# Seven block products of a pair of tiles in place of eight, for 728 of the 1092 product columns

## The diff under test

Two tiles that follow each other form a pair. For the banks of columns 0 to 363 and 364 to 727, the pair's product is taken as a 2 by 2 block product: blocks A11, A12 (first tile, the two halves of the contraction of 1024) and A21, A22 (second tile), and B11, B12, B21, B22 of the weights (two halves of the contraction by two banks of columns). It is computed with seven block products in Winograd's form of Strassen's algorithm: P1, P6, P2, P5, P7, P3, P4, each of 4 chunks of the contraction times 3 passes. For it, GpSimd makes four sums of blocks of the transposed input (S1 to S4) for each pair and four of the weights (T1 to T4) once; ScalarE and VectorE split these into high and low parts too; ScalarE copies P1 out of PSUM (`snapshot`), and VectorE makes five sums of products (`add`). Some of these sums are taken in PSUM, by letting a product accumulate on another. The third bank (the last 296 output columns, 64 of A, 4 of the gate) keeps its two whole products, C1 and C2. The first pair is computed with whole products for all of its six banks (C1, C2, Z11, Z22, Z12, Z21), since the weights and T1 to T4 are still being made.

With it come a new order of work in all queues, a pair as the unit of the loop (7 turns of two pairs), one routing step for both tiles of a pair, the residual added in place in the tile of x, one store for each tile with waits on it, two buffers of the transposed input in place of four, and rows of the mixing bias fetched for each pair by a DMA from a DRAM tensor.

The core of the diff:

```diff
+A11, A12, A21, A22, S1, S2, S3, S4 = range(8)
+B11, B21, B22, T1, T3, T2, T4 = range(7)
+
+C1, C2, Z11, Z22, Z12, Z21 = range(1, 7)
+PIECES = 6
+
+PC1, PC2, P1, P6, P2, P5, P7, P3, P4 = range(1, 10)
+PRODUCTS = 9
+
+SU2, SV, S22, S12, S21 = range(1, 6)
+SUMS = 5
...
+        TILE = {C1: 0, C2: 1, Z11: 0, Z22: 1, Z12: 0, Z21: 1}
+        OBANK = {C1: 0, C2: 1, Z11: 2, Z22: 0, Z12: 1, Z21: 2}
+        COLS = {C1: slice(FULL, O), C2: slice(FULL, O), Z11: slice(0, CB), Z21: slice(0, CB),
+                Z12: slice(CB, FULL), Z22: slice(CB, FULL)}
+
+        Z_FIRST = {C1: r0, C2: r1, Z11: pa, Z22: pb, Z12: r0, Z21: r1}
+        Z_LATER = {C1: r0, C2: r1, Z11: pa, Z22: sv[:, :], Z12: sx[:, :], Z21: su[:, :]}
...
+            def t_sum(n, h, first, second):
+                ks = slice(2 * h, 2 * h + 2)
+                nc.gpsimd.tensor_tensor(wb_raw[:, n, ks, :], wb_raw[:, first, ks, :], wb_raw[:, second, ks, :],
+                                        ALU.subtract).then_inc(s_tsum, 1)
+
+            def s_sums(i, j):
+
+                def free(n):
+                    pool.wait_ge(s_z, Z12 if is_pair(i, j, 1) else product(i, j - 1, n))
+
+                for t in range(2):
+                    pool.wait_ge(s_raw_in[t], count(i, j, 16, 16))
+                free(P5)
+                nc.gpsimd.tensor_tensor(s_raw[:, S1 - 4, :], raw[:, 1, 0:HB], raw[:, 1, HB:H],
+                                        ALU.add).then_inc(s_ssum, 1)
+                pool.wait_ge(s_ssum, count(i, j, 4, -3))
+                nc.gpsimd.tensor_tensor(s_raw[:, S2 - 4, :], s_raw[:, S1 - 4, :], raw[:, 0, 0:HB],
+                                        ALU.subtract).then_inc(s_ssum, 1)
+                free(P7)
+                nc.gpsimd.tensor_tensor(s_raw[:, S3 - 4, :], raw[:, 0, 0:HB], raw[:, 1, 0:HB],
+                                        ALU.subtract).then_inc(s_ssum, 1)
+                free(P3)
+                pool.wait_ge(s_ssum, count(i, j, 4, -2))
+                nc.gpsimd.tensor_tensor(s_raw[:, S4 - 4, :], raw[:, 0, HB:H], s_raw[:, S2 - 4, :],
+                                        ALU.subtract).then_inc(s_ssum, 1)
...
+            def a_hi(i, j, n):
+
+                t, h = (n - A11) // 2, (n - A11) % 2
+                act.wait_ge(s_raw_in[t], count(i, j, 16, 16))
+                if is_pair(i, j, 1):
+                    act.wait_ge(s_z, (Z12, Z21)[t])
+                else:
+                    act.wait_ge(s_z, product(i, j - 1, {A11: P1, A12: P2, A21: PC2, A22: P4}[n]))
+                nc.scalar.activation(xh[:, n, :], raw[:, t, h * HB:(h + 1) * HB], ACT.Copy).then_inc(s_ah, 1)
...
+            def snapshot(i, j):
+                act.wait_ge(s_z, product(i, j, P1))
+                act.wait_ge(s_zl, count(i, j, PIECES, 0))
+                nc.scalar.activation(su[:, :], pa, ACT.Copy).then_inc(s_snap, 1)
...
+            def add(i, j, n):
+
+                dve.wait_ge(s_z, product(i, j, {SU2: P6, SV: P5, S22: P7, S12: P3, S21: P4}[n]))
+                if n == SU2:
+                    dve.wait_ge(s_snap, count(i, j, 1, 0))
+                else:
+                    dve.wait_ge(s_sum, total(i, j, n - 1))
+                to, of, bank = {SU2: (su, su, pb), SV: (sv, su, r0), S22: (sv, sv, r1),
+                                S12: (sx, su, r0), S21: (su, su, r1)}[n]
+                nc.vector.tensor_tensor(to[:, :], bank, of[:, :], ALU.add).then_inc(s_sum, 1)
...
             def step(i, j):
+                last = is_pair(i, j, PAIRS - 1)
+                if not is_pair(i, j, 1):
+                    add(i, j - 1, S21)
+                a_lo(i, j, A22)
+                z_lo(i, j - 1, Z21)
+                residual(i, j - 1, Z22)
+                s_lo(i, j, S2)
+                residual(i, j - 1, Z12)
+                bd_lo(i, j, 0)
+                s_lo(i, j, S1)
+                bd_lo(i, j, 1)
+                residual(i, j - 1, Z21)
+                if is_pair(i, j, 1):
+                    t_lo(R22, T2)
+                z_lo(i, j, C1)
+                s_lo(i, j, S3)
+                s_lo(i, j, S4)
+                if not last:
+                    mixing_weights(i, j + 1, 0)
+                    mixing_weights(i, j + 1, 1)
+                z_lo(i, j, C2)
+                route(i, j)
+                add(i, j, SU2)
+                if is_pair(i, j, 1):
+                    t_lo(R21, T4)
+                if not last:
+                    a_lo(i, j + 1, A11)
+                z_lo(i, j, Z11)
+                if not last:
+                    a_lo(i, j + 1, A12)
+                add(i, j, SV)
+                if not last:
+                    a_lo(i, j + 1, A21)
+                residual(i, j, C1)
+                residual(i, j, C2)
+                add(i, j, S22)
+                residual(i, j, Z11)
+                z_lo(i, j, Z22)
+                add(i, j, S12)
+                z_lo(i, j, Z12)
+
+            run(dve, step)
...
+            def term(o, n, kk, hi, lo, start, stop, passes=range(3)):
+                cols = slice(kk * P, (kk + 1) * P)
                 for p in passes:
+                    a, w = ((xh, hi), (xl, hi), (xh, lo))[p]
+                    last = nc.tensor.matmul(o, a[:, n, cols], w, start=start and p == 0, stop=stop and p == 2,
+                                            skip_group_check=True)
+                return last
+
+            def block_term(o, n, w, kk, start, stop):
+                return term(o, n, kk, wbh[:, w, kk, :], wbl[:, w, kk, :], start, stop)
+
+            def mix(i, j, n):
+                t, at = TILE[n], (n - 1) % 2
+                pe.wait_ge(s_zl, count(i, j, PIECES, n))
+                if n in (C1, C2):
+                    pe.wait_ge(s_bdl, count(i, j, 2, t + 1))
+                if n >= Z22 or not is_pair(i, j, 0):
+                    pe.wait_ge(s_y, count(i, j, PIECES, n - 3))
+                o = p_o[:, OBANK[n], 0:CB]
+                nc.tensor.matmul(o, bd[:, t, 0, :], zh[:, at, :], start=True, stop=False)
+                nc.tensor.matmul(o, bd[:, t, 1, :], zh[:, at, :], start=False, stop=False)
+                nc.tensor.matmul(o, bd[:, t, 0, :], zl[:, at, :], start=False, stop=True).then_inc(s_mix, 1)
...
+            def whole(i, j, t, o, k):
+                done = term(o, A11 + 2 * t + k // KH, k % KH, wch[:, k, :], wcl[:, k, :], k == 0, k == KC - 1)
+                if k == KC - 1:
+                    done.then_inc(s_z, 1)
+
+            def half(o, n, w, kk, opens=True):
+                done = block_term(o, n, w, kk, opens and kk == 0, kk == KH - 1)
+                if kk == KH - 1:
+                    done.then_inc(s_z, 1)
...
             def step(i, j):
+                pe.wait_ge(s_al, count(i, j, 4, 2))
+                if is_pair(i, j, 1):
+                    pe.wait_ge(s_zl, Z12)
+                else:
+                    pe.wait_ge(s_sum, total(i, j - 1, S12))
+                for k in range(KC):
+                    whole(i, j, 0, r0, k)
+                    if k == 1:
+                        mix(i, j - 1, Z12)
+                        lora(i, j - 1, Z12)
+                    if k == 5:
+                        mix(i, j - 1, Z21)
+                        lora(i, j - 1, Z21)
+                pe.wait_ge(s_al, count(i, j, 4, 4))
+                for k in range(KC):
+                    whole(i, j, 1, r1, k)
+                    if k == 4:
+                        mix(i, j, C1)
+                for kk in range(KH):
+                    half(pa, A11, B11, kk)
+                pe.wait_ge(s_sl, count(i, j, 4, -3))
+                if is_pair(i, j, 1):
+                    pe.wait_ge(s_tl, 6)
+                for kk in range(KH):
+                    half(pb, S2, T2, kk)
+                    if kk == 1:
+                        mix(i, j, C2)
+                pe.wait_ge(s_snap, count(i, j, 1, 0))
+                for kk in range(KH):
+                    half(pa, A12, B21, kk, opens=False)
+                pe.wait_ge(s_sl, count(i, j, 4, -2))
+                for kk in range(KH):
+                    half(r0, S1, T1, kk)
+                    if kk == 1:
+                        transpose_u(i, j)
+                mix(i, j, Z11)
+                pe.wait_ge(s_sl, count(i, j, 4, -1))
+                for kk in range(KH):
+                    half(r1, S3, T3, kk)
+                    if kk == 1:
+                        lora(i, j, C1)
+                        lora(i, j, C2)
+                lora(i, j, Z11)
+                pe.wait_ge(s_sl, count(i, j, 4, 0))
+                pe.wait_ge(s_sum, total(i, j, SV))
+                for kk in range(KH):
+                    half(r0, S4, B22, kk, opens=False)
+                pe.wait_ge(s_sum, total(i, j, S22))
+                if is_pair(i, j, 1):
+                    pe.wait_ge(s_tl, 8)
+                for kk in range(KH):
+                    half(r1, A22, T4, kk, opens=False)
+                    if kk == 1:
+                        mix(i, j, Z22)
+                        lora(i, j, Z22)
+
+            run(pe, step)
```

(228 more changed lines are left out.)

668 lines of the change are left out of this document (325 added, 343 removed).

## What the kernel has to compute

```python
def cond(x, embedding, W0, b0, W1, b1, W2, b2, weight, bias_k):
    h = gelu(embedding @ W0 + b0)
    h = gelu(h @ W1 + b1)
    att = softmax(h @ W2 + b2)                               # 64 x 8
    agg_w = einsum('bk,koi->boi', att, weight[..., 0])       # 64 x 64 per batch
    agg_b = att @ bias_k
    return einsum('boi,bih->boh', agg_w, x) + agg_b[:, :, None]

def ffn(h, W, b, A, B, gate_w, gate_b):                      # h: 4096 x 1024
    out = h @ W.T + b                                        # W: 1024 x 1024
    scores = h @ gate_w.T + gate_b                           # 4 scores
    selected = argmax(scores)                                # rank 8, 16, 32 or 64
    return out + (h @ A[:r].T) @ B[:, :r].T                  # r of the selected rank, row by row

out = x + ffn(cond(x, cond_128, ...), W, b, A, B, gate_w, gate_b)
```

## Where the time went without the edit

| | before |
|---|---|
| median of 3 runs | 492.41 us (491.9 to 527.56) |
| the profiled execution, its time | 492.56 us |
| its span | 490.4 us |
| granted TensorE clock, mean | 0.999 |
| busy TensorE | 477.5 us (97%), 2883 matmuls |
| busy VectorE | 248.2 us (51%) |
| busy ScalarE | 133.7 us (27%) |
| busy GpSimd | 25.8 us (5%) |
| HBM read and written | 38.99 and 16.78 MB, 114 GB/s |

### Its profile

How to read it: one execution, slowest core, us unless ns; L and a number is a source line. 1 busy time by engine, 2 the same in 40 slices (tenths; PEclk the granted TensorE clock), 3 DMA queues, 4 the chain that set the end, 5 groups by cost and what they waited for, 6 DMA issues and landing times.

```text
span 490.4 us, 8228 instructions
## 1 busy us (share of the span) xinstructions
PE 477.5 (97%) x2883; PEld 473.8 (97%) x2883; DVE 248.2 (51%) x669; ACT 133.7 (27%) x308; POOL 25.8 (5%) x76
## 2 busy tenths in 40 slices
PE   4989999999999999999999999999999999999996
PEld 4979999999999999999999999999999999999996
DVE  4686644545554444554454555445455445455523
ACT  5533323231223222122323122322212232212211
POOL 4011000000000000000000000000000000000000
PEclk9999999999999999999999999999999999999999
DMA  8951523333212333311333322233332133321102
GB/s 284 320 189 45 183 76 128 130 129 128 88 73 95 128 128 128 125 65 66 128 128 128 128 84 82 91 128 128 128 123 72 65 125 128 128 86 43 44 1 86
DMA packets 16572, 55.98 MB, mean 114 GB/s; under 512 B 2257, under 2 KB 3121, under 8 KB 16562
## 3 DMA queue, kind: packets, MB, share of 16 engines
q1 hardware_dynamic: 16418, 55.78, 33.0%
q10 hardware_dynamic: 144, 0.07, 0.0%
HBM read 38.99 MB, written 16.78 MB: 114 GB/s over the span
## 4 chain that ended last, share of the span: by engine, by line
PE 95%; DVE 2%; DMA 1%; ACT 1%; issue 0%; SPq 0%; DVEq 0%; ACTq 0%
PE p_z L628 76%; PE p_out L647 3%; PE p_out L651 3%; PE p_out L648 3%; PE p_out L664 3%; PE p_out L665 3%; PE p_out L628 1%; PE p_out L682 1%; DMA wraw<-in_wag 1%; PE p_z L656 1%; DVE aggw L454 0%; DVE prod L451 0%; DVE wl L439 0%; DVE bt_l L578 0%; DVE cs_l L576 0%; DVE xtl L445 0%
## 5 line engine op out<-in xcount | busy, mean ns | idle before, releaser
L628 PE MATMUL p_z<-wh,xth 128*128 128x364 f32 x752 | 250.3, 333 | 2.9 <-ACT wh L350 2.6
L628 PE MATMUL p_z<-wh,xtl 128*128 128x364 f32 x752 | 246.8, 328 | 0.0
L628 PE MATMUL p_z<-wl,xth 128*128 128x364 f32 x752 | 246.4, 328 | 0.0
L468 DVE TENSOR_TENSOR zl<-p_z,zh 128x364 fp32r<-128x364 f32 x94 | 50.5, 537 | 198.6 <-ACT zh L372 198.5
L628 PEld LDWEIGHTS p_z<-wh,xth 128*128 128x128 f32 x752 | 141.4, 188 | 4.6 <-issue 3.0
L628 PEld LDWEIGHTS p_z<-wh,xtl 128*128 128x128 f32 x752 | 141.6, 188 | 0.0
L628 PEld LDWEIGHTS p_z<-wl,xth 128*128 128x128 f32 x752 | 141.4, 188 | 0.0
L372 ACT ACTIVATE zh<-p_z 128x364 fp32r<-128x364 f32 x94 | 44.6, 474 | 168.1 <-PE p_z L628 168.0
L445 DVE TENSOR_TENSOR xtl<-xtin,xth 128x1024 fp32r<-128x1024 f32 x31 | 38.0, 1225 | 15.9 <-ACT xth L357 15.9
L647 PE MATMUL p_out<-zh,bd 128*128 128x364 f32 x96 | 31.5, 328 | 2.2 <-DVE cs_l L587 2.2
L357 ACT ACTIVATE xth<-xtin 128x1024 fp32r<-128x1024 f32 x31 | 32.9, 1060 | 1.8 <-DMA xtin<-in_xt 1.1
(11 more groups left out here) (94 smaller groups left out, 300.2 us busy)
## 6 DMA issues: line engine op xcount, KB each, us to landing
xin<-in_x SPq DMA_DIRECT2D x32, 512.0 KB, 4.6
xtin<-in_xt SPq DMA_DIRECT2D x31, 512.0 KB, 5.1
out<-wraw SPq DMA_DIRECT2D x31, 512.0 KB, 3.0
wraw<-in_wag SPq DMA_DIRECT2D x8, 546.0 KB, 7.9
wraw<-in_bt SPq DMA_DIRECT2D x2, 256.0 KB, 8.6
xtin<-in_xt SPq DMA_DIRECT2D x1, 384.0 KB, 5.7
out<-wraw SPq DMA_DIRECT2D x2, 182.0 KB, 2.3
kern<-in_kernels SPq DMA_DIRECT2D x2, 128.0 KB, 11.3
```

What stands on the lines that cost most here:

```text
L468: nc.vector.tensor_tensor(zl[:, at, :], z_place(i, j, m), zh[:, at, :].bitcast(F32), ALU.subtract).then_inc(s_zl, 1)
L628: last = nc.tensor.matmul(z_place(i, j, m), a[:, q, k * P:(k + 1) * P], w[:, k, n * CB:(n + 1) * CB], start=k == 0 and p == 0, stop=k == K ...
```

## Forecast, written ahead of the run

The prediction took TensorE, never idle in the loop, to bound the kernel: 492.4 - 29.5 (matmuls removed) + 1.5 (allowance per pair) + 1 (longer end) = 465.4 us. It predicted 465 us, range 458 to 476.

## Measured

Run time went down by 3.9%.

| | before | after |
|---|---|---|
| median | 492.62 us | 473.82 us (473.18 to 474.93, 4 runs) |
| ratio to before, 95% interval | | 0.9614 [0.9588, 0.9641] |
| span of the profiled execution | 490.4 us | 472.0 us |
| TensorE busy, matmuls | 477.5 us, 2883 | 453.1 us, 2703 |
| VectorE busy | 248.2 us | 338.3 us |

A forecast was written before the change was run, and what follows sets the result against it.

The forecast's parts named there:

- 12 matmuls fewer in each of 15 pairs: TensorE, all pairs but the first: 84 matmuls replace 96, at 0.164 us each, 29.5 us less in all.
- The added work of VectorE, ScalarE and GpSimd fits in the loop: Per pair of 26.9 us: VectorE about 20 us, ScalarE about 10, GpSimd's four added sums 4 to 10; all fit.
- the 20 forecast: VectorE's busy time per pair after added low parts and sums, less 1 us for joint routing: about 20 of 26.9 us.
- the 1 to 2.5 us of the estimate: One GpSimd 512-column sum: 1 us if it scales as VectorE does, 2.5 us if it goes by columns.
- The 0.1 us allowed per pair: Loop allowance, stated after the tight links where a bank is written again: 0.1 us per pair, 1.5 us in all.
- A chain at the end that is 1 us longer: Kernel end: a chain of sum, split, mix and low-rank matmuls remains, 1 us longer than before.
- As much waiting at the start again, no more: Start: waits of 2.6 and 2.2 us for weights and column sums recur, no more, with weight sums on GpSimd.
- a way to the other side: Each pair: VectorE's fixed order or GpSimd's sums slowing VectorE; 2.2 us per pair ends at 497 us; slower: 0.04.

## Review

### Why the forecast direction was right and 8 us were missing

The kernel went from 492.6 to 473.8 us. The forecast was 465.4, made of 29.5 us less for TensorE, 1.5 us for small waits in the loop, 1 us for a longer end, and no more waiting at the start than before (2.6 and 2.2 us).

- **TensorE bounds the kernel, and 12 matmuls fewer in each of 15 pairs are 29.5 us less: right.** 180 matmuls went, and in the loop TensorE issues 608 in 100 us without a gap, before 610.
- **The added work of VectorE, ScalarE and GpSimd fits in the loop: right.** From 60 to 440 us TensorE waits for nothing; VectorE is busy for 72% of it. The sizes were near: VectorE 19 us per pair (0.72 of 26.9) for the 20 forecast. GpSimd's sum of 512 columns takes 1.3 us where it is alone, inside the 1 to 2.5 us of the estimate. The 0.1 us allowed per pair was used, though not for a wait: from one pair's transposes to the next it is 27.07 us, and two tiles took 28.95 before, so a pair saves 1.88 us where 12 matmuls at 0.164 are 1.97.
- **"A chain at the end that is 1 us longer": about right.** At 467 us TensorE waits 0.9 us for the last low part, a wait that the kernel before does not have.
- **"As much waiting at the start again, no more": wrong, and the whole miss.** This is the main cause of the missing time: at the start, GpSimd's eight differences of weights ran beside VectorE's low parts, and VectorE's instructions that read two operands from SBUF were held up by them. Two of 728 columns went from 1.73 to 4.11 us, two of 64x64 from 0.45 to as much as 2.92 us. VectorE has no idle time there and TensorE waits for its results, so TensorE waited 4.5 us ahead of the first mixing matmul, 2.8 us ahead of the first transpose, and 2.5 us ahead of a later mixing: 9.8 us from 20 to 66 us, where the kernel before waits 2.5 us. With these differences cut to a few columns (the products then come out wrong) and nothing else changed, the kernel took 463.7 us, 10.1 us less and 1.7 us under the forecast. Some 1 us of the 10.1 lies ahead of the first difference and is not theirs. With memsets in their place, which kept GpSimd busy nearly as long, it took 464.0 us, so neither GpSimd's being busy nor a late result is the cause. In the kernel before, twelve differences of a spare tile that nobody uses cost 5.9 us (493.0 to 498.9 us).
- **The forecast named this cause as a way to the other side ("GpSimd's sums slow VectorE"), but looked for it in the loop only.** It is there too: half of the low parts of the input blocks fall beside GpSimd's sums and take 1.08 us on average, the others 0.69 us. VectorE has slack in the loop, and TensorE waits for nothing there. At the start it has none. The prediction checked for the loop whether each engine's own work would fit, and priced VectorE's rows as if it ran alone.
- **Part of the loss is the clock.** The clock granted to TensorE fell to 0.57 in the window from 36 to 40 us, after TensorE had been idle for 4.5 us: 12 matmuls from 36.50 to 39.95 us took 3.45 us, where 12 at full clock take 2.0, so 1.5 us. An idle time of 2.2 us at the same place in the kernel before was followed by full clock (1.00), and so were the changed kernel's later ones of 2.8 and 2.5 us. The Trainium skill, TensorE: Matmul & The Clock Gate, Part 1, has the array's clock at 1.2 GHz when idle and at 2.4 GHz when busy. By that rule the trace agrees for the wait of 4.5 us, with 0.305 us from one matmul to the next after it and 0.166 us later; the shorter waits left the clock where it was.

Load and order alone do not explain it. Putting the first mixing matrix ahead of the weights' low part left the time where it was (473.5 us): TensorE waited 8.1 us in all instead of 9.8, but a second stretch of 3.4 us at half clock took that back. So the order does matter to the waits, by 1.7 us, and not to the time. Moving the eight differences to VectorE made it 477.7 us, but for a reason that was again contention in part: GpSimd's sums of the input then ran beside them, and six took 9.39 us. With the sums of the input held until later, six took 5.28 us and the kernel 472.7 us. That this is still 9 us above the 463.7 us shows the other part: eight differences on VectorE are 7 us of its own time on the path of the start, and TensorE's wait behind them was 7.1 us, with half clock after it. How a start would do in which the weight sums meet neither engine's busy stretch was not tried.

### What to carry to other kernels

Work given to GpSimd is not free for VectorE: where VectorE is on the path, its instructions with two SBUF operands beside a GpSimd sum or difference have to be priced with the hold-up, up to the rest of the GpSimd instruction under way, and that weighs most on the small ones (here 0.22 us for a 64x64 tile became 1.2 to 1.7 us in three of four, beside differences of about 2 us). Check the start of a kernel by itself: a change that is sound in a loop with slack can lose a third of its gain where the same engines have none. And a wait of TensorE can be paid twice: the one of 4.5 us cost 1.5 us more at the lower clock behind it, one of 2.2 us nothing. The length of the one wait does not settle it: in the kernel with the first mixing matrix made earlier a wait of 2.9 us was followed by half clock, in the changed kernel one of 2.8 us was not.

### What the runs showed of the hardware

- VectorE beside GpSimd's differences in SBUF: two SBUF operands, slowed (64x64 from 0.22 to as much as 1.7 us, 128x512 from 0.69 to 1.47 us); one SBUF operand in a reduction, not slowed (0.69 us both); one operand from PSUM, not slowed (0.53 us both); the cast from SBUF to SBUF of 128x128, slowed (0.23 to 1.43 us). The Trainium skill, GPSIMD Engine Reference, section 1 (Specifications), says that GpSimd shares its SBUF interfaces with VectorE and contends with VectorE's instructions in a 2-port mode or with two SBUF inputs. By that rule the traces agree for the instructions with two inputs beside sums and differences, with the numbers above; the cast, with one input, would be its other case, though no run shows the mode that it was in.
- The two take turns, an instruction at a time, where they meet: VectorE's 64x64 instruction that started at 34.62 us, just behind a GpSimd difference of 34.55 to 36.27 us, ended at 36.35 us.
- The hold-up is mutual: GpSimd's sum of 512 columns takes 1.3 us alone and was seen at 3.26 us beside VectorE's; a difference of 364 columns took 3.89 us, and 0.95 us alone.
- A GpSimd memset of 128x728 (0.7 us) slowed none of VectorE's two-operand instructions beside it (two of 728 columns 1.74 us, two of 64x64 0.44 us). The cast beside one took 0.55 us instead of 0.23, seen once.
